# Ten of thirteen node pairs computed inside the edge loop of a graph layer

## The diff under test

Pairs 0 to 9 are computed within passes of the edge loop that come after their nodes' last edges: pairs 0 to 4 in turns 2 to 6 of the loop, one per turn, pairs 5 to 9 in the passes that begin at 148, 156, 166, 175 and 184. The last two turns are written out. An early pair takes eight passes. In steps 0 to 4 TensorE makes one product each, behind the pass's second layer, in the accumulator of the edges' first layer (`ps_l0`): layer 0, 1, 2, and two halves of a product with identity and output weights side by side. ScalarE reads each out, and TensorE opens the next edge group's first layer only then. In steps 5 and 7 VectorE computes the norm and the result, and the sync engine stores it some passes later. Pairs 10 to 12 stay at the end. The flag now also says whether the windows at the passes have moved past each pair; if they have not, all pairs are computed at the end.

```diff
+    PLAIN = 2
+    LOOPED = 5
+    SHIFT = 5
+    STARTS = [I1 + (PLAIN + q) * LOOP + SHIFT for q in range(LOOPED)] + [I2 - 31, I2 - 23, I2 - 13, I2 - 4, I2 + 5]
+    EARLY = len(STARTS)
+    AHEAD = 4
...
+        idwo = sb("idwo", [P, 2 * P])
+        wno = idwo[:, P:2 * P]
+        wn0z = sb("wn0z", [P, 3 * H])
+        scratch = natf[:, :, :].rearrange("p b e -> p (b e)")
+        ea, eb, eres = (scratch[:, k * NODES:(k + 1) * NODES] for k in range(3))
...
+            def early_out(q):
+                sp.wait_ge(s_eres, q + 2)
+                sp.dma_start(out[bass.ds(q * (2 * NODES), 2 * NODES), :].rearrange("(b p t) d -> p b (t d)", p=P, t=HALF),
+                             eres.rearrange("p (b e) -> p b e", b=2)).then_inc(s_eout, 16)
...
 # ScalarE, in edge_iter, behind h1
+                if early and early[1] < 5:
+                    q, step = early
+                    act.wait_ge(s_em, q * 5 + (step + 1))
+                    if step == 3:
+                        act.wait_ge(s_eres, q + 1)
+                    if step == 0:
+                        ins = act.activation(ea, ps_l0[:, :], ACT.Relu, bias=bias2[:, 0:1])
+                    elif step == 1:
+                        ins = act.activation(eb, ps_l0[:, :], ACT.Relu, bias=bias2[:, 1:2])
+                    elif step == 2:
+                        ins = act.activation(ea.rearrange("d (t p) -> d t p", p=P),
+                                             ps_l0[:, :].rearrange("d (p t) -> d t p", t=HALF), ACT.Relu, bias=bias2[:, 2:3])
+                    else:
+                        ins = act.activation(eo[:, 2 * step - 6:2 * step - 4, :].rearrange("p t e -> p (t e)"), ps_l0[:, :], ACT.Copy)
+                    ins.then_inc(s_eh, 1)
...
+                if early and early[1] == 6:
+                    act.wait_ge(s_evar, early[0] + 1)
+                    root_step(P, 0, TILES).then_inc(s_eroot, 1)
...
 # VectorE, at the end of edge_iter
+                if early and early[1] in (5, 7):
...
+                    if step == 5:
+                        dve.wait_ge(s_eh, q * 5 + 5)
+                        for t in range(TILES):
+                            last = nc.vector.bn_stats(bn[:, t, :], eo[:, t // 2, (t % 2) * H:(t % 2 + 1) * H])
+                        link(last)
+                        mean_steps(link, P, 0, TILES)
+                        var_step(P, 0, TILES).then_inc(s_evar, 1)
+                    else:
+                        dve.wait_ge(s_eroot, q + 1)
+                        rstd_steps(link, P, 0, TILES, 0)
+                        dve.wait_ge(s_eout, q * 16 + 16)
+                        link(nc.vector.tensor_tensor(
+                            eres.rearrange("p (h t d) -> p t h d", h=2, d=H),
+                            eo[:, :, P:2 * P].rearrange("p t (h d) -> p t h d", d=H),
+                            rstd[:, 0, 0:TILES].rearrange("p (t h) -> p t h", h=2).unsqueeze(3).to_broadcast([P, HALF, 2, H]),
+                            ALU.mult))
+                        r = eres.rearrange("p (t d) -> p t d", d=H)
+                        nc.vector.tensor_tensor(r, r, xn[:, bass.ds(q * TILES, TILES), :], ALU.add).then_inc(s_eres, 1)
...
 # VectorE, before the loop
+            for q in range(EARLY + 1):
+                c0 = CPG * (STARTS[q - 1] - AHEAD) if q else 0
+                c1 = CPG * (STARTS[q] - AHEAD) if q < EARLY else CHUNKS
+                last = dve.memset(need_row[:, c0:c1], float(2 * NODES * q))
+            last = nc.vector.tensor_copy(have_row[:, 0:REALC], base_row[:, 0:REALC])
+            link(last)
+            link(nc.vector.tensor_tensor(have_row[:, 0:REALC], have_row[:, 0:REALC], need_row[:, 0:REALC], ALU.subtract))
+            link(nc.vector.tensor_reduce(early_bad[:, :], have_row[:, 0:REALC], AX.X, ALU.min))
+            link(nc.vector.tensor_tensor(bad[0:1, 1:2], bad[0:1, 1:2], early_bad[:, :], ALU.min))
...
 # TensorE, in edge_iter
                 if opens:
+                    if early and 0 < early[1] < 6:
+                        pe.wait_ge(s_eh, early[0] * 5 + early[1])
                     pe.wait_ge(s_xb, i + 1)
                     pe.matmul(ps_l0[:, 0:n], wl0e[:, :], xT[:, GROUP // 2:GROUP // 2 + n], start=True, stop=False)
...
                 if opens:
                     pe.wait_ge(s_h0, i + 1)
                     pe.matmul(ps_l1[:, 0:n], wl1[:, :], h0[:, 0:n], start=True, stop=True).then_inc(s_l1, 1)
+                if early and early[1] < 5:
+                    q, step = early
+                    if step == 0:
+                        pe.wait_ge(s_add, i * CPG - AHEAD * CPG)
+                        for h in range(2):
+                            if isinstance(q, int):
+                                c0 = (2 * q + h) * NODES
+                                last = pe.matmul(ps_l0[h * H:(h + 1) * H, :], wn0[:, :], node_in[:, c0:c0 + NODES],
+                                                 start=True, stop=True)
+                            else:
+                                last = pe.matmul(ps_l0[:, :], wn0z[:, H - h * H:3 * H - h * H],
+                                                 node_in[:, bass.ds(q * (2 * NODES) + h * NODES, NODES)],
+                                                 start=(h == 0), stop=(h == 1))
+                    else:
+                        pe.wait_ge(s_eh, q * 5 + step)
+                        if step < 3:
+                            last = pe.matmul(ps_l0[:, :], (wn1, wn2)[step - 1][:, :], (ea, eb)[step - 1], start=True, stop=True)
+                        else:
+                            for t in range(2):
+                                c = (2 * step - 6 + t) * P
+                                last = pe.matmul(ps_l0[:, t * 2 * P:(t + 1) * 2 * P], ea[:, c:c + P], idwo[:, :],
+                                                 start=True, stop=True)
+                    last.then_inc(s_em, 1)
...
 # every engine's node part is now a function of a set of pairs
+        last_nodes, again = Nodes(EARLY, PAIRS, "n"), Nodes(0, EARLY, "r")
```

More of the change, by code:

```diff
@@ L101, in columns_of, with early_at, early_in_loop @@
             return p0, p1, n, LISTS[y][0], y
+    def early_at(i):
+        for q, s in enumerate(STARTS):
+            if 0 <= i - s < 8:
+                return q, i - s
+    def early_in_loop(n, r):
+        found = early_at(I1 + PLAIN * LOOP + r)
+        if found:
+            return n - PLAIN, found[1]
     def taken(g):
@@ L248, in gnn_layer, with __init__ @@
         s_sums = sem("s_sums")
[L249 to L252, removed]
+        s_rsums = sem("s_rsums")
+        class Nodes:
+            def __init__(self, q0, q1, name):
+                self.q0, self.count = q0, q1 - q0
+                self.n0, self.n1, self.n2, self.nt, self.no = (sem(f"s_{name}{k}") for k in "012to")
+                self.h0, self.h1, self.h2 = (sem(f"s_{name}h{k}") for k in "012")
+                self.st, self.res, self.scaled = sem(f"s_{name}st"), sem(f"s_{name}res"), sem(f"s_{name}scaled")
+                self.var, self.root = sem(f"s_{name}var"), sem(f"s_{name}root")
+                self.out = [sem(f"s_{name}out0"), sem(f"s_{name}out1")]
+                self.outs = [sum(16 * ((min(2 * q + 2, NBLK) - 2 * q > (2 * q + 2 >= NBLK)) + (2 * q + 2 >= NBLK))
+                                 for v, q in enumerate(range(q0, q1)) if v % 2 == k) for k in range(2)]
+        last_nodes, again = Nodes(EARLY, PAIRS, "n"), Nodes(0, EARLY, "r")
+        s_em, s_eh, s_est = sem("s_em"), sem("s_eh"), sem("s_est")
+        s_evar, s_eroot, s_eres, s_eout = sem("s_evar"), sem("s_eroot"), sem("s_eres"), sem("s_eout")
         s_xs = sem("s_xs")
-        s_out = [sem("s_out0"), sem("s_out1")]
         def attr_rows(e0, chunks, parts):
@@ L394, in _, with turn @@
             own_regs = [sp.alloc_register(f"own_row{c}") for c in range(EACH)]
-            with sp.Fori(0, LOOPS) as n:
+            def early_out(q):
+                sp.wait_ge(s_eres, q + 2)
+                sp.dma_start(out[bass.ds(q * (2 * NODES), 2 * NODES), :].rearrange("(b p t) d -> p b (t d)", p=P, t=HALF),
+                             eres.rearrange("p (b e) -> p b e", b=2)).then_inc(s_eout, 16)
+            def turn(n, out_at):
                 for k in range(2):
@@ L398, in _ @@
                     for q in range(SLOTS):
+                        if k * SLOTS + q in out_at:
+                            early_out(out_at[k * SLOTS + q])
                         load_attr(n * LOOP + (first - 7 + q), (first - 7 + q) % 2)
@@ L406, in _ @@
                             sp.dma_start(own[p:p + 1, k, 1, :], h_tab[bass.ds(own_rows[e], 1), :]).then_inc(s_own[k], 16)
+            LATER = 14
+            sp.sem_inc(s_eout, 16)
+            with sp.Fori(0, PLAIN + 1) as n:
+                turn(n, {})
+            with sp.Fori(PLAIN + 1, PLAIN + 1 + LOOPED) as n:
+                turn(n, {STARTS[0] + LATER - (OWN - 7) - (PLAIN + 1) * LOOP: n - (PLAIN + 1)})
+            rest = LOOPS - 1
```

(185 more changed lines are left out.)

40 lines of the change are left out of this document (3 added, 37 removed).

## What the kernel has to compute

```python
def _mlp(h, w0, b0, w1, b1, w2, b2, g, be, wo, bo):
    h = jax.nn.relu(h @ w0 + b0)
    h = jax.nn.relu(h @ w1 + b1)
    h = jax.nn.relu(h @ w2 + b2)
    mu = jnp.mean(h, axis=-1, keepdims=True)
    var = jnp.mean(jnp.square(h - mu), axis=-1, keepdims=True)
    h = (h - mu) / jnp.sqrt(var + EPS) * g + be
    return h @ wo + bo

h = jnp.maximum(_layernorm(x, axis=-1), 0.0)
# of the layer, with x = h:
msg = jnp.concatenate([x[row], edge_attr], axis=1)
msg = _mlp(msg, w1_0, b1_0, ..., b1_o)
agg = jax.ops.segment_sum(msg, col, num_segments=x.shape[0])
h = jnp.concatenate([x, agg, u[batch]], axis=1)
return x + _mlp(h, w2_0, b2_0, ..., b2_o)      # the model adds x once more
```

## The kernel as it stood

| | before |
|---|---|
| time, median of 3 runs | 2010.05 us (2009.74 to 2013.13) |
| profiled execution: its time, its span | 2014.09 us, 2012.3 us |
| busy: TensorE, VectorE, ScalarE, GpSimd | 75%, 69%, 54%, 72% of the span |
| chain that ended last: GpSimd's gathers (L474) | 51% of the span |
| gathers into `hrow` (L474) | 1452, 951 ns each |
| ScalarE, one 128x512 ReLU from an accumulator (L565) | 686 ns |
| granted TensorE clock, mean | 0.913 |

### Its profile

The page is one execution under the profiler, slowest core; times in us unless marked ns, Lnnn a source line. Parts: engine busy times, 40 slices in busy tenths (PEclk is TensorE's granted clock), DMA queues, the critical chain, the costliest instruction groups (busy, mean ns, idle before and its releaser), DMA issues.

```text
span 2012.3 us, 48153 instructions
## 1 busy us (share of the span) xinstructions
PE 1505.9 (75%) x7574; PEld 850.2 (42%) x7574; DVE 1391.3 (69%) x8026; ACT 1077.7 (54%) x4793; POOL 1457.3 (72%) x1540
## 2 busy tenths in 40 slices
PE   1478888587777777787877777777777778777787
PEld 1245554344444334444444444443444444444444
DVE  7467777488687676767776777677676677655555
ACT  5235554276566556655665566566566556533332
POOL 7777777777777777777777777777777777777612
PEclk9689999799899999988998989999998889988989
DMA  6622223422222222222222222222222222222101
GB/s 188 132 53 58 58 58 46 51 59 60 56 56 58 55 59 55 60 54 59 55 60 55 54 59 54 55 57 53 58 54 54 61 54 54 58 54 53 35 22 44
DMA packets 178397, 119.49 MB, mean 59 GB/s; under 512 B 41182, under 2 KB 152151, under 8 KB 178071
## 3 DMA queue, kind: packets, MB, share of 16 engines
q0 software_dynamic: 48320, 49.53, 13.0%
q1 hardware_dynamic: 129607, 66.48, 12.5%
q10 hardware_dynamic: 144, 0.63, 0.1%
HBM read 106.69 MB, written 6.40 MB: 56 GB/s over the span
## 4 chain that ended last, share of the span: by engine, by line
POOL 52%; issue 19%; PE 14%; ACT 5%; DVE 4%; SPq 4%; DMA 2%; DVEq 0%; POOLq 0%; ACTq 0%
POOL hrow L474 51%; SPq L406 2%; PE l L1005 2%; PE agg L1023 2%; PE l L1015 2%; PE l L982 2%; DMA arow<-in_edge_attr_dram 1%; ACT node_in L574 1%; ACT h L579 1%; PE agg L1032 1%; SPq L392 1%; ACT h L553 1%; PE tb L972 1%; POOL own L474 1%; PE l L1113 1%
## 5 line engine op out<-in xcount | busy, mean ns | idle before, releaser
L474 POOL DMA_INDIRECT hrow<-h_tab,src_tab x1452 | 1380.4, 951 | 443.0 <-issue 442.7
L812 DVE TENSOR_SCALAR onehot<-iota,dst_tab,rstd 128x64 f32<-128x64 f32 x1564 | 375.0, 335 | 0.8
L565 ACT ACTIVATE h<-l,w 128x512 f32<-128x512 f32 x196 | 134.5, 686 | 446.9 <-PE l L1015 407.9
L546 ACT ACTIVATE xcol<-node_in 64x1 f32 x3456 | 345.9, 185 | 6.6
L982 PE MATMUL l<-h,w 128*128 128x512 f32 x392 | 223.9, 653 | 157.5 <-ACT h L579 156.7
L990 PE MATMUL ta<-ident,hrow 128*128 128x128 f32 x746 | 138.4, 313 | 196.2 <-DMA hrow<-h_tab,src_tab 164.1
L790 DVE RECIPROCAL st<-st 128x8 f32<-128x8 f32 (+1 forms) x198 | 40.4, 204 | 314.5 <-ACT st L299 310.5
L1005 PE MATMUL l<-xT,w 128*128 128x512 f32 x392 | 249.9, 726 | 0.0
L990 PEld LDWEIGHTS ta<-ident,hrow 128*128 128x128 f32 x746 | 96.9, 157 | 332.5 <-DMA hrow<-h_tab,src_tab 247.7
L1023 PE MATMUL agg<-onehot,cen 128*64 128x64 f32 x3128 | 225.7, 226 | 8.7 <-DVE onehot L812 8.7
L1037 PE MATMUL l<-h,w 128*128 128x512 f32 x392 | 222.8, 651 | 0.3 <-ACT h L565 0.3
(11 more groups left out here) (165 smaller groups left out, 1750.5 us busy)
## 6 DMA issues: line engine op xcount, KB each, us to landing
arow<-in_edge_attr_dram SPq DMA_DIRECT2D x195, 256.0 KB
own<-h_tab SPq DMA_DIRECT2D x2304, 0.2 KB
hrow<-h_tab,src_tab POOLq DMA_INDIRECT x1452
node_in<-zeros SPq DMA_DIRECT2D x1, 3328.0 KB, 24.6
xn<-in_x_dram SPq DMA_DIRECT2D x3, 1024.0 KB, 10.3
h_tab<-hn SPq DMA_DIRECT2D x3, 1024.0 KB
out_dram<-hn SPq DMA_DIRECT2D x12, 256.0 KB, 2.1
nat<-in_src_dram SPq DMA_DIRECT2D x1, 768.0 KB
```

The costliest lines, as they stand in the source:

```text
L474: pool.indirect_dma_start(out=to, out_offset=None, in_=table, in_offset=bass.IndirectOffsetOnAxis(ap=indices(j)[0:n, :], axis=0)).then_inc ...
L546: act.activation(xcol[LISTS[y][1] * H:(LISTS[y][1] + 1) * H, x, p:p + 1], node_in[H:P, bass.ds(col_rows[p - p0], 1)], ACT.Copy)
L812: last = nc.vector.tensor_scalar(onehot[:, j, q, :], iota[:, :], dst_tab[:, bass.ds(i * CPG - CPG + q // 2, 1), q % 2:q % 2 + 1], rstd[:, ...
```

## Expected

GpSimd's gathers were taken to pace the kernel up to about 1904 us, TensorE the node part from 1925.0 us. Sum: 2010 - 54.5 (ten pairs) + 2 (remaining lag) = 1957.5 us; predicted 1957 us, range 1950 to 1972.

## Measured

Faster: a run takes 2.5% less time than it did.

The changed kernel takes 1961.26 us (median of 4 runs, 1960.78 to 1962.46) against 2010.76 us beside it: a ratio of 0.9753, 95% interval 0.9736 to 0.9770, so 49.5 us faster.

The account below looks back on a forecast made before the run.

Parts of the forecast that it names:

- The main cause, and the size of what was taken away: Node part at the end, paced by TensorE: ten of thirteen pairs leave it, 10 x 5.45 = 54.5 us less.
- The added work costs the edge part nothing: Edge loop: about 10 us of TensorE work a pair is absorbed, since gathers run up to eight groups ahead.
- the step that failed: Edge loop: about 10 us a pair fits TensorE's wait for gathered rows, 20 us a turn, later 10 to 12 us.
- What is left over at the end: At the last edge group: what remains of TensorE's lag counts, 0 to 5 us, entered as 2 us.
- The way to a slower end: GpSimd's gathers: VectorE's traffic or longer code adds 0.05 us each, 60 us, ending at 2016 us; slower had chance 0.04.

## Afterwards

### Why the prediction was right, and where it was not

**The main cause, and the size of what was taken away: right.** The time fell by 49.5 us because ten of thirteen node pairs left the serial end, where each holds TensorE for 5.4 us while no edge work is left. The prediction took 54.5 us for them; the trace shows 54.8 us less from the first node product to the end. Shown by adding them back: with the ten pairs in the loop and all thirteen at the end as well, the kernel took 2015.95 us against 1959.89 us for the changed kernel run beside it, 56.1 us more, and 54.6 us of that lie in the node part.

**The added work costs the edge part nothing: right.** With the ten pairs left out altogether, the kernel took 1961.00 us, no less than the 1959.89 us of the changed kernel beside it. GpSimd's gathers, which set the pace of the edge part, went on at 950 ns each with 0.30 us between them, as before.

**Why it costs nothing: the step that failed.** The prediction set about 10 us of TensorE work a pair (the products, and a hold of the next layer behind each) against TensorE's wait for gathered rows. That wait was 140.9 us with the ten pairs and 141.4 us without them. What the added products used was another idle time: the place between the second and the third layer, where TensorE waits for ScalarE to read out the second layer. There were 160 such waits without the pairs (128.5 us) and 111 with them (88.8 us), for 50 products added. That is not the whole account: in these two traces the products were busy 5.6 us a pair and TensorE waited 1.9 us a pair longer for the read-out of the third layer, against 4.0 us a pair less for that of the second; the other 3.5 us came from the edges' own products, which were busy that much less at a mean granted clock of 0.94 against 0.92. That the sum held although it named the wrong wait is partly luck: the sound part of the argument was that GpSimd, and not TensorE, set the pace.

What a pair costs where TensorE and ScalarE rather than GpSimd set the pace was seen for one pair, with two of eight gathers left out and after the loop's end, at a granted clock of 1.00. Each product is put just behind the second layer's product, lasts 0.86 us on the chain and stands in for 0.76 us of waiting; a pass took 7.62 us and one with an added product 7.62 to 7.79 us. That pair made the passes 0.17 us longer. The two whole kernels with those gathers left out, 1883.81 us with the change and 1937.53 us without it, say less: in the loop the sync engine then set a pace of 9.2 us a group, and TensorE had slack again.

**What is left over at the end: too small, and of another kind.** The prediction allowed 0 to 5 us of TensorE's lag behind the last gather and entered 2 us. Between the 54.8 us taken out and the 49.5 us gained stand 5.3 us. A lag of the early pairs was not seen: without them the kernel was no faster. What came instead was a jump: 2.6 us of issue more between the last window sum and the first node product, because the block with the slow path, which is skipped, now holds a second pass over ten pairs. With that pass taken out the gap fell from 2.76 to 0.14 us, and the kernel took 1958.23 us against 1959.89 us. The other 2.7 us are not explained (see below); in a second set of runs, 2010.94 us before and 1959.89 us after, they are some 1 us.

**The way to a slower end: did not happen.** The prediction's rival was that VectorE's added work or the written-out turns slow each gather by 0.05 us, 60 us in all. The gathers took 950 ns each as against 951 ns.

**Left open.** With all thirteen pairs at the end the changed code took 5.0 us more than the kernel before (interval 0.15 to 0.34%). The jump explains 2.4 us. The rest is not the early pairs, whose removal changed nothing; whether it belongs to the check before the loop, for which TensorE waits 9.7 us against 5.6 us, or to the written-out turns was not tried. The traces can't tell, since the pace of the gathers itself differs by as much from one execution to another: the 1,100 gathers from the 300th on take 1376.7 us in the kernel before, 1376.4 us in the changed kernel and 1379.1 us with all pairs at the end, in one execution of each, though the last two have the same code up to there.

### What to carry to other kernels

A serial end can be folded into the loop before it at almost no price if each piece is put where the loop's slowest chain changes engines: a product placed right behind another one runs while ScalarE reads that one out. Read the wait to fill from the view of waits by line, not from the engine's idle time as a whole: 141 us of waiting for gathered rows stayed untouched here, and the wait for one read-out fell by 40 us. Look at the neighbouring waits and the granted clock as well before a balance is called closed: half of the 40 us came back as waits for another read-out, and the edges' own products ran shorter. A fallback that never runs is not free: longer code inside a skipped block cost 2.6 us here where it is jumped over, and it did so on the path that ends last.

### What the runs showed of the hardware that was not expected

- Skipping the longer block cost 2.6 us, with two instruction packets in that stretch where the kernels with the shorter block had none.
- Two engines set nearly the same pace. GpSimd's gathers gave about 9.5 us a group; with a quarter of them gone the sync engine's sixteen one-row loads a group held the loop at 9.2 us (8.85 and 9.17 us in turn, and 2.4 us at the start of each turn), so the kernel gained 73 us and not 160.
- TensorE's mean granted clock rose with the work added: between 720 and 1770 us it was 0.93 to 0.94 in the changed kernel and 0.91 to 0.92 with the ten pairs left out, a mean below the upper of its levels, 2.4 GHz, in both. In the changed kernel TensorE had 49 fewer waits for the second layer's read-out. The time did not follow, since GpSimd set the pace: 1959.89 us with the pairs, 1961.00 us without.
